# Moving the low halves of x to GpSimd and the transposes of half its tiles to DMA transfers in a fused layer kernel

**Profiler page.** One profiled execution on the slowest core, in us unless ns is written; L12 is line 12 of the kernel. 1 busy time (PEld: TensorE's weight loads), 2 busy tenths in 40 slices (PEclk: granted clock), 3 DMA queues, 4 the chain that ended last, 5 costly groups with the idle time before them and its releaser, 6 DMA issues.

```text
span 1311.3 us, 28663 instructions
## 1 busy us (share of the span) xinstructions
PE 1268.3 (97%) x10712; PEld 697.5 (53%) x10712; DVE 1000.2 (76%) x2270; ACT 757.2 (58%) x1302; POOL 808.6 (62%) x554
## 2 busy tenths in 40 slices
PE   6799999989999998999999999999999999999998
PEld 3354444434444445665556656566565665655543
DVE  7788489786556777888888888888888888888221
ACT  5556021112222247888888788778877877877500
POOL 1000224223334228898999999999999999999700
PEclk9899999999999999999999999999999999999999
DMA  7647956623646446576653233343484464432241
GB/s 277 239 150 144 252 161 197 183 84 107 222 147 187 139 113 83 67 111 112 97 161 116 95 109 114 102 143 123 122 196 121 122 170 107 114 91 70 69 145 54
DMA packets 177481, 177.52 MB, mean 135 GB/s; under 512 B 75712, under 2 KB 133056, under 8 KB 177344
## 3 DMA queue, kind: packets, MB, share of 16 engines
q1 hardware_dynamic: 161024, 159.96, 46.7%
q10 hardware_dynamic: 16320, 15.73, 3.7%
HBM read 108.13 MB, written 59.90 MB: 128 GB/s over the span
## 4 chain that ended last, share of the span: by engine, by line
PE 70%; DVE 16%; SPq 4%; issue 3%; DMA 2%; ACT 2%; ACTq 1%; POOL 1%; POOLq 0%; DVEq 0%
PE bank L233 8%; PE bank L234 8%; PE bank L235 8%; PE bank L763 8%; PE bank L1497 8%; PE bank L1140 5%; PE bank L1525 5%; PE bank L1142 5%; PE bank L1141 5%; PE bank L1526 5%; DVE arena L783 2%; DVE arena L997 2%; SPq L1192 2%; ACTq L814 1%; PE bank L586 1%
## 5 line engine op out<-in xcount | busy, mean ns | idle before, releaser
L1280 POOL TENSOR_TENSOR arena<-arena 128x768 f16<-128x768 f32 x384 | 627.6, 1663 | 65.4 <-DVE arena L1421 56.4
L1352 ACT ACTIVATE arena<-bank 128x512 f32<-128x512 f32 x448 | 262.7, 587 | 70.1 <-PE bank L1497 69.7
L780 DVE CUSTOM_DVE_ANT_0 bank<-bank,arena 128x128 f32<-128x128 f32 (+3 forms) x512 | 241.7, 500 | 74.9 <-PE bank L763 74.9
L1359 ACT ACTIVATE arena<-arena 128x768 f16<-128x768 f32 (+1 forms) x320 | 248.3, 776 | 6.1
L233 PE MATMUL bank<-wslot,xnT_h 128*128 128x512 f16 x640 | 243.1, 380 | 2.8 <-DVE arena L1436 1.4
L235 PE MATMUL bank<-wslot,xnT_l 128*128 128x512 f16 x640 | 242.4, 379 | 0.0
L234 PE MATMUL bank<-wslot,xnT_h 128*128 128x512 f16 x640 | 241.9, 378 | 0.0
L763 PE MATMUL bank<-arena 96*128 96x512 f16 (+3 forms) x768 | 221.0, 327 | 5.1 <-DVE arena L783 5.1
L1497 PE MATMUL bank<-arena 98*128 98x128 f16 (+3 forms) x1152 | 220.9, 273 | 4.5 <-DMA arena<-arena 4.4
L945 POOL TENSOR_TENSOR arena<-arena 128x512 f32<-128x512 f32 x32 | 52.5, 1641 | 239.6 <-DVE arena L1020 239.5
L1140 PE MATMUL bank<-xnT_h,arena 128*128 128x512 f16 x512 | 194.8, 380 | 5.2 <-DVE arena L1020 4.5
(11 more groups left out here) (123 smaller groups left out, 1659.2 us busy)
## 6 DMA issues: line engine op xcount, KB each, us to landing
arena<-v_scr SPq DMA_DIRECT2D x64, 130.0 KB, 2.4
arena<-in_L_attn_x SPq DMA_DIRECT2D x16, 512.0 KB, 8.1
q_scr<-arena ACTq DMA_DIRECT2D x64, 128.0 KB
w_scr<-arena SPq DMA_DIRECT2D x32, 256.0 KB, 2.2
arena<-q_scr SPq DMA_DIRECT2D x64, 128.0 KB, 2.6
arena<-k_scr SPq DMA_DIRECT2D x64, 128.0 KB, 2.5
wslot<-w_scr SPq DMA_DIRECT2D x16, 512.0 KB, 4.2
arena<-in_L_attn_x SPq DMA_DIRECT2D x32, 256.0 KB, 3.1
```

Source lines behind the costliest of these rows:

```text
L1280: nc.gpsimd.tensor_tensor(p_l[:, n % 2, cs], p32[:, cs], p_h[:, n % 2, cs], ALU.subtract).then_inc(s_lop, 1)
L1352: act.activation(p32[:, 512 * u:512 * u + 512], src, ACT.Exp, scale=scale).then_inc(s_exp, 1)
```

**Starting point.**

- time, median of 3 runs: 1314.97 us (1314.12 to 1316.09)
- time of the profiled execution: 1313.1 us
- span of the profile: 1311.3 us, mean granted clock of TensorE 0.995
- busy, TensorE / VectorE / ScalarE / GpSimd: 97% / 76% / 58% / 62%
- TensorE busy from 40 to 50 us: 2.64 of 10 us
- TensorE busy from 110 to 128.4 us: 15.39 of 18.4 us
- TensorE busy from 245 to 275 us: 25.45 of 30 us
- TensorE busy from 480 to 500 us: 14.86 of 20 us
- GpSimd, subtraction of 128 x 768 elements in attention (L1280): 1663 ns each

**Reference program.**

```python
x = L0_attn_x                                    # (2, 1024, 1024) float32
xn = _layernorm(x, axis=-1)
q = (xn @ wq).reshape(b, s, H, HD)               # H = HD = 32
k = (xn @ wk).reshape(b, s, H, HD)
v = (xn @ wv).reshape(b, s, H, HD)
q, k = _apply_rotary(q, cos, sin), _apply_rotary(k, cos, sin)
scores = jnp.einsum('bqhd,bkhd->bhqk', q, k) * scale     # causal mask, softmax
out = jnp.einsum('bhqk,bkhd->bqhd', probs, v).reshape(b, s, d)
w = ((unpacked - zero) * scale).reshape(OUT_F, IN_F)
x = x + out @ wo + jnp.einsum('bsi,oi->bso', xn, w)
```

**Change tried.** GpSimd makes the low halves of tiles 2 to 15 instead of VectorE. Tiles 8 to 15 are no longer transposed by TensorE: SyncE issues a DMA transpose for each half, straight from the half tile into xnT, and the halves of these tiles have three buffers instead of two. The statistics of tiles 4 to 7 go in two groups of two, the statistics come behind the copies of the transposed tiles, and two of their small operations are folded into others. The q/k products wait for the transposed tiles 8 to 15 one block at a time. The last unpacking moves one product later. At the hand-over to attention a store, three waits of GpSimd, an evacuation on VectorE and the filling matmuls of the first pair are placed anew.

```diff
--- before.py
+++ after.py
@@ -166,6 +166,9 @@
         nib = words(23616, 1024).bitcast(I32)
         xh = words(24704, 1024).bitcast(F16).rearrange("p (k a e) -> p k a e", k=2, a=2)
         xl = words(25728, 1024).bitcast(F16).rearrange("p (k a e) -> p k a e", k=2, a=2)
+
+        xh_third = words(26752, 512).bitcast(F16).rearrange("p (a e) -> p a e", a=2)
+        xl_third = words(27264, 512).bitcast(F16).rearrange("p (a e) -> p a e", a=2)
         wa = words(24704, 2048).rearrange("p (a n) -> p a n", a=2)
         job_out = words(24704, 2048).bitcast(F16).rearrange("p (k r n) -> p k r n", k=2, r=2)
 
@@ -238,9 +241,12 @@
                 yield
 
 
-        GROUPS1 = [(0, 2), (2, 2), (4, 4), (8, 4), (12, 4)]
+        GROUPS1 = [(0, 2), (2, 2), (4, 2), (6, 2), (8, 4), (12, 4)]
+        FIRST_OF = {t0: g for g, (t0, n) in enumerate(GROUPS1)}
         GROUP_OF = {t: g for g, (t0, n) in enumerate(GROUPS1) for t in range(t0, t0 + n)}
         SLABS_AT = {1: 2, 2: 1, 3: 2, 4: 1, 5: 2}
+
+        FIRST_DMA = 8
         s_id = sem("ident_ready")
         s_wv = [sem(f"wv_loaded{c}") for c in range(4)]
         s_bg = [sem(f"weight_loaded{c}") for c in range(4)]
@@ -261,6 +267,7 @@
         s_xh = sem("xn_high_ready")
         s_xl = sem("xn_low_ready")
         s_tr = sem("xn_transposed")
+        s_xt = [[sem(f"xn_{part}_moved{k}") for k in range(3)] for part in ("high", "low")]
         s_th = sem("xnT_high_stored")
         s_tl = sem("xnT_low_stored")
         s_v = sem("v_product_ready")
@@ -270,6 +277,32 @@
         s_all2 = sem("qk_max_all_ready")
         s_up2 = sem("qk_scale_ready")
 
+        def place(t):
+            return t % 2 if t < FIRST_DMA else (t - FIRST_DMA) % 3
+
+        def half_at(t, part):
+
+            k = place(t)
+            return (xh_third, xl_third)[part] if k == 2 else (xh, xl)[part][:, k]
+
+        def turned(eng, t, part):
+
+            if t >= FIRST_DMA:
+                wait(eng, s_xt[part][place(t)], 16 * ((t - FIRST_DMA) // 3 + 1))
+            else:
+                wait(eng, s_tr, 2 * t + part + 1)
+
+        def half_free(eng, t, part):
+
+            if t < FIRST_DMA + 2:
+                if t >= 2:
+                    turned(eng, t - 2, part)
+            elif t == FIRST_DMA + 2:
+
+                wait(eng, s_v, 2)
+            else:
+                turned(eng, t - 3, part)
+
         def store_v(sp, it):
             wait(sp, s_id, 12)
             wait(sp, s_vh0, 8 * (it + 1))
@@ -300,6 +333,13 @@
                 else:
                     wait(sp, s_bgm, n - 3)
                 sp.dma_start(w_raw[:, 2 * (n % 4):2 * (n % 4) + 2, :], slabs[n]).then_inc(s_bg[n % 4], 16)
+
+            def turn_x(t):
+                for part, ready in ((0, s_xh), (1, s_xl)):
+                    wait(sp, ready, t + 1)
+                    sp.dma_start_transpose(xnT[part][:, :, t * P:(t + 1) * P],
+                                           half_at(t, part).rearrange("p a e -> p (a e)")
+                                           ).then_inc(s_xt[part][place(t)], 16)
 
             load_x(0)
             load_x(1)
@@ -321,14 +361,20 @@
             load_x(14)
             load_x(15)
             load_slab(7)
+            turn_x(8)
+            turn_x(9)
             store_v(sp, 0)
             for w in range(2):
                 wait(sp, s_bgm, 5 + w)
                 for a in range(2):
                     sp.dma_start(qk_raw[:, w, 4 * a:4 * a + 4], qk_views[w][:, a, :, 0:256]).then_inc(s_raw[w], 16)
+            for t in range(10, 14):
+                turn_x(t)
             wait(sp, s_bgm, 7)
             sp.dma_start(cosb, cos_t).then_inc(s_tab, 16)
             sp.dma_start(sinb, sin_t).then_inc(s_tab, 16)
+            turn_x(14)
+            turn_x(15)
 
         def norm_pool(pool):
             pool.memset(ident[:], 0.0).then_inc(s_id, 1)
@@ -343,8 +389,16 @@
             pool.wait_ge(s_wmax, 1)
             pool.partition_all_reduce(w_absmax[:, 2:3], wmx[:, 4:5], P, RMAX).then_inc(s_wall, 1)
 
-            pool.wait_ge(s_bgm, 9)
-            pool.partition_all_reduce(w_absmax[:, 0:2], wmx[:, 13:15], P, RMAX).then_inc(s_all2, 1)
+
+            pool.wait_ge(s_xl, 2)
+            for t in range(2, TT):
+                if t == 14:
+                    pool.wait_ge(s_bgm, 9)
+                    pool.partition_all_reduce(w_absmax[:, 0:2], wmx[:, 13:15], P, RMAX).then_inc(s_all2, 1)
+                pool.wait_ge(s_xh, t + 1)
+                half_free(pool, t, 1)
+                nc.gpsimd.tensor_tensor(half_at(t, 1), xt[:, t % 8].rearrange("p (e a) -> p a e", a=2), half_at(t, 0),
+                                        ALU.subtract).then_inc(s_xl, 1)
 
         def norm_act(act):
             def deviation(g):
@@ -359,9 +413,9 @@
                 act.activation(xt[:, t % 8], xt[:, t % 8], ACT.Identity, bias=shift[:, g % 2, r:r + 1],
                                scale=rstd[:, g % 2, r:r + 1]).then_inc(s_xn, 1)
                 wait(act, s_xn, t + 1)
-                wait(act, s_tr, 2 * (t - 2) + 1)
-                wait(act, s_xl, t - 1)
-                act.activation(xh[:, t % 2], xt[:, t % 8].rearrange("p (e a) -> p a e", a=2),
+                half_free(act, t, 0)
+                wait(act, s_xl, t - 1 if t < FIRST_DMA + 2 else t - 2)
+                act.activation(half_at(t, 0), xt[:, t % 8].rearrange("p (e a) -> p a e", a=2),
                                ACT.Copy).then_inc(s_xh, 1)
 
             def transposed(t):
@@ -403,11 +457,12 @@
             normal(2)
             normal(3)
             for k in range(1, 8):
-                if 2 * k + 2 in (4, 8, 12):
-                    deviation(GROUP_OF[2 * k + 2])
-                transposed(2 * k)
-                transposed(2 * k + 1)
+                if 2 * k < FIRST_DMA:
+                    transposed(2 * k)
+                    transposed(2 * k + 1)
                 if k < 7:
+                    if 2 * k + 2 in FIRST_OF:
+                        deviation(FIRST_OF[2 * k + 2])
                     normal(2 * k + 2)
                     normal(2 * k + 3)
                 else:
@@ -448,15 +503,13 @@
                 chain(nc.vector.reciprocal(r, sd[:, g % 2, 0:n]))
                 chain(nc.vector.tensor_tensor(t, v, r, ALU.mult))
                 chain(nc.vector.tensor_tensor(t, t, r, ALU.mult))
-                chain(nc.vector.tensor_scalar(t, t, -0.5, 1.5, ALU.mult, ALU.add))
-                chain(nc.vector.tensor_scalar(t, t, XN_SCALE, None, ALU.mult))
+                chain(nc.vector.tensor_scalar(t, t, -0.5 * XN_SCALE, 1.5 * XN_SCALE, ALU.mult, ALU.add))
                 chain(nc.vector.tensor_tensor(r, r, t, ALU.mult))
-                chain(nc.vector.tensor_tensor(t, mv[:, g % 2, 0:n, 0], r, ALU.mult))
-                nc.vector.tensor_scalar(shift[:, g % 2, 0:n], t, -1.0, None, ALU.mult).then_inc(s_rs, 1)
+                nc.vector.scalar_tensor_tensor(shift[:, g % 2, 0:n], mv[:, g % 2, 0:n, 0], -1.0, r,
+                                               ALU.mult, ALU.mult).then_inc(s_rs, 1)
 
             def x_low(t):
                 dve.wait_ge(s_xh, t + 1)
-                wait(dve, s_tr, 2 * (t - 1))
                 nc.vector.tensor_tensor(xl[:, t % 2], xt[:, t % 8].rearrange("p (e a) -> p a e", a=2), xh[:, t % 2],
                                         ALU.subtract).then_inc(s_xl, 1)
 
@@ -513,18 +566,16 @@
             for c in range(3, IC):
                 wv_low(c)
             v_low(0)
-            x_low(2)
-            x_low(3)
-            variance(2)
             slab = 0
             for k in range(1, 8):
-                if 2 * k + 2 in (4, 8, 12):
-                    inverse(GROUP_OF[2 * k + 2])
-                transposed(2 * k)
-                transposed(2 * k + 1)
+                if 2 * k < FIRST_DMA:
+                    transposed(2 * k)
+                    transposed(2 * k + 1)
+                if k == 1:
+                    variance(2)
                 if k < 7:
-                    x_low(2 * k + 2)
-                    x_low(2 * k + 3)
+                    if 2 * k + 2 in FIRST_OF:
+                        inverse(FIRST_OF[2 * k + 2])
                 else:
                     for ab in range(2):
                         dve.wait_ge(s_qwh, ab + 1)
@@ -536,8 +587,8 @@
                 for n in range(SLABS_AT.get(k, 0)):
                     slab_max(slab)
                     slab += 1
-                if 2 * k + 4 in (8, 12):
-                    variance(GROUP_OF[2 * k + 4])
+                if 2 * k + 4 in FIRST_OF:
+                    variance(FIRST_OF[2 * k + 4])
                 if k == 5:
                     dve.wait_ge(s_bgm, 8)
                     for w in range(2):
@@ -607,16 +658,17 @@
                     ins = v_chunk(1, n, c)
                     if c == IC - 1:
                         ins.then_inc(s_v, 1)
+                if c == IC - 2:
+                    transposes(2)
             for t in range(2, 8):
-                transposes(2 * t - 2)
```

(41 more changed lines are left out.)

**Effect.** The edit cost 0.88% of the run time.

The changed kernel took 1325.62 us (median of 4 runs, 1324.22 to 1327.53), the kernel before 1315.03 us; the ratio is 1.0088, 95% interval 1.0070 to 1.0105. It became slower by about 10.6 us. Its profiled execution took 1325.31 us with a span of 1323.1 us.

What follows compares the result with a forecast made beforehand. Between 40 and 128 us TensorE was taken to set the pace, held up by making the transposed x. Saving 13.5 us at the q/k start, 4 at unpacking and 2 at hand-over, about 19.5, gave 1295 us (1286 to 1307).

Steps and rivals of the forecast that it cites:

- 7.2 us of TensorE's transposes removed: Ahead of the q/k products: TensorE no longer transposes tiles 8 to 15, four times 1.79 us, saving 7.2 us.
- 4 us from the earlier copies for tile 2: Second V product: statistics come behind the copies it needs, taking back 4 us of the 7.4 us wait on them.
- GpSimd is idle there and its low halves are only a little slower: Before the q/k products: idle GpSimd takes twelve to fourteen subtractions; its low half is slower than VectorE's; VectorE's 2.3 us go.
- The transfers' results are wanted only 20 us after the first q/k product: The 16 DMA transposes, 4.1 to 4.5 us each to land, are needed only by the third and fourth q/k product.
- What is won at the start of the q/k products lasts to the end: From the q/k products on TensorE has hardly a gap, so the 13.5 us won at their start should last.
- 4 of 4.5 us from the unpacking moved by one product: In the q/k stage: unpacking moved by one product gives its 4.5 us wait time to shrink, by about 4.
- 2 of 3.7 us at the hand-over: At the hand-over to attention, where maximum rows come by DMA: the new placing saves 2 of 3.7 us.
- The strongest way to the other side, 1320 us: The 16 transfers run one after another, 69 us, ahead of unpacking loads; TensorE loses some 25 us; slower: chance 0.07.

**Why the prediction was wrong.**

Forecast were 1295 us (1286 to 1307), faster by 1.5%. Measured were 1325.62 us against 1315.03, a ratio of 1.0088 (1.0070 to 1.0105): slower, outside of the range.

The main cause: the 16 DMA transposes stand in SyncE's one queue among two 2 MB stores of V and the loads for the unpacking, and wait there for GpSimd. With TensorE transposing these tiles again and all else as changed, the kernel took 1315.26 us, ratio to the kernel before 1.0003 (0.9985 to 1.0021). So these transfers, put in the place of TensorE's transposes, account for all of the loss, about 10 us. They cost it in two ways:

- They held up the V products. Behind the first store of V (issued at 97.9 us, landed 16.4 us later) and four loads of q/k weights, the transpose of tile 10 was issued at 110.8 us and took 6.0 us to issue; free of that, an issue takes 1.3 us. Tile 13 needs tile 10's buffer, so ScalarE stood 8.7 us at tile 13's high half, with V's evacuation behind that in its order, and TensorE waited 13.45 us for a bank; the granted clock then was 0.58. With that store alone moved behind the transposes of tiles 10 to 13, the longest such wait was 5.1 us, the q/k products began at 127.4 us instead of 136.4, and the kernel took 1320.35 us, ratio 1.0039 (1.0023 to 1.0056).
- They held up the unpacking. The last two tiles' transposes waited 10.1 us for GpSimd, the second store of V stood behind them, and the program issues the unpacking's loads only when that store has landed, so that the unpacking began at 179.7 us instead of 164.4. With that second store alone put ahead of these two tiles' transposes, the unpacking began at 173.7 us and the kernel took 1320.1 us, ratio 1.0027 (1.0014 to 1.0041), though the q/k products began no earlier. The store was issued at 145.0 us instead of 129.6; that move brought it to 138.2, so 6.8 us of the delay were these transposes. The rest goes with the V products of the first point, as the store needs the last of them (its last matmul began at 136.2 us instead of 127.5).

Each move gave back half of the loss or a little more, and both together no more than one (1321.52 us, ratio 1.0047, 1.0030 to 1.0065). With both, the next transpose took 16.6 us to issue behind the two stores, and the unpacking's loads, though issued 3.6 us earlier than with the second store alone moved, landed 2.8 us later (176.5 us against 173.7). So it is shown that the queue's order matters, by about 5 us for either of two moves. Not shown is how much of the rest is the transfers' own load: in the 120 us around them they raised the mean busy share of the DMA engines from 0.73 to 0.90 (0.88 to 0.91 in every order tried). Whether some order would cost nothing is not shown either.

Point by point:

- **7.2 us of TensorE's transposes removed.** They went, but off the path: in their stead TensorE waited for V's bank, 16.6 us in all.
- **4 us from the earlier copies for tile 2.** Right, and too small: tile 2's V product began at 43.2 us instead of 49.7, 6.5 us earlier. Of that 0.9 us was left when tile 6's product ended (109.5 us against 110.4), and the wait behind it took more.
- **GpSimd is idle there and its low halves are only a little slower.** They took 2.14 us each instead of 1.22. What the prediction left out is GpSimd's other work: the all-reduce of the weights' maxima now stands between the low halves of tiles 13 and 14. In the changed kernel it took 0.37 us and had 6.2 us of idle time ahead of it (in part a wait for its input, ready at 128.4 us) and 8.1 us behind it; without the DMA transposes, TensorE waited 7.2 us for the low half of tile 14 alone, and its q/k products began at 135.8 us, later than in the kernel before. This fits that the rest of the change, too, brought nothing; no kernel with the all-reduce in another place was run. The Trainium skill, GPSIMD Engine Reference, section 2.1 (Instruction dispatch), says that the first call to a freshly loaded kernel pays for loading its code, about 6 us, with no instruction in the profile. The idle time behind the all-reduce (8.1 us here, 6.8 us without the transposes, though the inputs of the next low half were ready) is of that size, but it lies in front of the element-wise instruction, and no run here shows what GpSimd did in it.
- **The transfers' results are wanted only 20 us after the first q/k product.** This is the step that failed first. It asked when the results are read and not when their source buffers come free: with three buffers, tile 11 waits for tile 8's transfer and tile 13 for tile 10's, and what stands behind that wait on ScalarE (V's evacuation) is wanted at once. With V's evacuation put ahead of that wait, the 13.4 us wait vanished, and a 17.4 us wait for the q/k weights' scale took its place, by way of GpSimd.
- **What is won at the start of the q/k products lasts to the end.** Refuted. In the changed kernel and six variants of it, whose q/k products began between 126.8 and 137.0 us, the last product came at whichever was later, within 0.2 us: 335.3 us behind the first one (137.0 to 472.3, 135.8 to 471.1), or 298.1 us behind the begin of the unpacking (179.7 to 477.8, 176.5 to 474.6). In the changed kernel the unpacking was the later of the two: by these distances the late start of the q/k products alone (136.4 us) would have given 471.7, not 477.8. With the first store alone moved, a start 1.0 us earlier than before still gave an end 2.7 us later, as the unpacking began at 174.6 us.
- **4 of 4.5 us from the unpacking moved by one product.** The one long wait at 268 us went, but 5.6 us came in four pieces between 199 and 257 us, as the unpacking began late. In a kernel where it began in time (the second store moved) none of over 0.3 us was left, so that part of the change does work.
- **2 of 3.7 us at the hand-over.** Not seen: the wait there was 5.6 us. With the old hand-over back, the changed kernel took 1327.05 us, ratio 1.0079 (1.0052 to 1.0106), so its new placing is not the cause.
- **The strongest way to the other side, 1320 us.** It was the right place (the queue ahead of the unpacking's loads) with the wrong mechanism: the transfers do not go one after another at 4.3 us each; they are issued 1.3 us apart. They are late because of what they stand behind and wait for. That its price was near what was measured is luck: it was made up of a loss of some 25 us of TensorE and a gain of 19.5 us, and the runs show neither.

The start of the q/k products could have been read better from the chain of waits of the kernel before (start, duration, what):

```profile
174.86 1.69 DVE arena L1037
...
253.76 7.22 DMA arena<-in_L_ffn_scale
```

From 170 us on it ran through VectorE's unpacking and the unpacking's loads. A TensorE that is busy all the time next to such a chain was no proof that it set the pace.

The Trainium skill, DMA: Bandwidth & Descriptors, section "Queues, rings and completion order", says that each DMA engine takes up the descriptors of one issuing engine's ring in order. The traces are in keeping with that, though they show the time of the issue and not the order of descriptors: a transpose that issues in 1.3 us when nothing is ahead took 6.0 us behind one V store and four loads, and 16.6 us behind two V stores with two table loads between them.

Open: of the 11.8 us by which the profiled span grew, 4.1 lie behind the last q/k product. In all six kernels with the transfers, the stretch from there to the end is 843.8 to 846.7 us, and in the two without them 840.4 and 841.2. Up to 2.8 us of that is the wait for the second pair's maximum rows (4.7 to 6.1 us against 3.3 and 3.7). What makes these rows land later, long after the last transpose of x, was not tried.

**What to carry to other kernels.**

A transfer put into an issuing engine's program delays what is issued behind it (here a store, by 6.8 us) and inherits the waits ahead of it: ask what its source buffer blocks while it waits, and what stands behind that wait on the engine that fills the buffer. Before time won at the head of a stage is counted at its end, look at which engine the chain of waits runs through in that stage, and count from the input that this engine waits for. When work moves to an idle engine, look at the instructions that it already has among the new ones, not only at its busy share.

**What the runs showed of the hardware.**

In the changed kernel a DMA transpose of 128 x 1024 float16 within on-chip memory landed 3.2 to 9.7 us after its issue (median 3.7). Over all kernels its issue alone took from 1.23 to 16.64 us, by what the queue held. In the changed kernel and its six variants GpSimd was idle for 6.8 to 8.7 us between an all-reduce of 0.37 us and the next element-wise instruction, whose inputs were ready, so that one small instruction among the low halves delayed them by far more than its own time. Over the 13 us without matmuls TensorE's mean granted clock was 0.58, and the next V product, begun at the lower level, took 13.3 us (123.1 to 136.4 us), where 48 matmuls 0.215 us apart take 10.3.
